# State bias added to the transposed state on GpSimd instead of by TensorE products, and weight centring moved one message round later

**Profiler page.** How to read it: one execution, slowest core, us unless ns; L and a number is a source line. 1 busy time by engine, 2 the same in 40 slices (tenths; PEclk the granted TensorE clock), 3 DMA queues, 4 the chain that set the end, 5 groups by cost and what they waited for, 6 DMA issues and landing times.

```text
span 106.4 us, 3094 instructions; the slowest of 8 cores (106.3 to 106.4 us)
## 1 busy us (share of the span) xinstructions
PE 98.1 (92%) x930; PEld 58.6 (55%) x930; DVE 76.2 (72%) x255; ACT 67.2 (63%) x165; POOL 33.1 (31%) x44
## 2 busy tenths in 40 slices
PE   2999999999987997998999989999999999999980
PEld 1448798978865843445765543654444343355440
DVE  1279446938969979899998879975796884325851
ACT  4294894757859767794167877606668566758600
POOL 6542520020030252555618004520500021714540
PEclk9999999999999999999999999999999999999999
DMA  1898499910000000000000000000000000000011
GB/s 40 134 254 290 117 254 218 236 50 0 0 0 0 6 0 3 0 9 0 0 6 3 0 3 0 6 0 6 0 0 0 0 0 6 6 0 6 0 49 49
DMA packets 1760, 4.67 MB, mean 44 GB/s; under 512 B 208, under 2 KB 976, under 8 KB 1616
## 3 DMA queue, kind: packets, MB, share of 16 engines
q1 hardware_dynamic: 1744, 4.47, 16.6%
HBM read 4.21 MB, written 0.26 MB: 42 GB/s over the span
## 4 chain that ended last, share of the span: by engine, by line
PE 78%; issue 6%; DVE 6%; POOL 3%; ACT 3%; POOLq 1%; DVEq 0%; ACTq 0%
PE PS L409 74%; POOL rstd_u L1673 2%; DVE probs L1456 1%; PE PS L765 1%; POOLq L109 1%; POOL yacc L1731 1%; DVE g L1326 1%; ACT square L932 1%; PE PS L432 1%; DVE h_res L1394 1%; DVE ytmp L1568 1%; ACT gring L932 1%; ACT pre L932 1%; PE PS L441 1%; DVE idle L1203 0%
## 5 line engine op out<-in xcount | busy, mean ns | idle before, releaser
L932 ACT ACTIVATE gring<-PS,late 128x512 f32<-128x512 f32 x36 | 23.1, 684 | 9.9 <-PE PS L409 9.9
L409 PE MATMUL PS<-gring,late 128*64 128x512 f32 x72 | 18.7, 598 | 0.0
L409 PE MATMUL PS<-idle 128*128 128x512 f16 (+1 forms) x47 | 13.3, 416 | 1.9 <-DVE idle L1203 1.9
L409 PE MATMUL PS<-xs,w_hi 128*64 128x512 f16 x72 | 14.3, 384 | 0.3 <-ACT gring L932 0.2
L409 PE MATMUL PS<-xs,w_lo 128*64 128x512 f16 x72 | 14.1, 379 | 0.0
L1673 POOL TENSOR_TENSOR rstd_u<-ve_u,minus_half 128x1 f32<-128x1 f32 x4 | 3.0, 757 | 20.9 <-ACT square L932 20.9
L409 PEld LDWEIGHTS PS<-xs,w_hi 128*64 128x64 f16 x72 | 4.6, 108 | 8.6 <-issue 7.3
L409 PEld LDWEIGHTS PS<-idle 128*128 128x128 f16 x47 | 4.9, 111 | 6.5 <-issue 4.5
L1549 DVE COPY mb<-PS 128x512 f32<-128x512 f32 x7 | 4.7, 685 | 5.1 <-PE PS L409 5.1
L1721 POOL TENSOR_TENSOR probs<-probs,decays 128x512 f32<-128x512 f32 x4 | 5.2, 1294 | 9.5 <-ACT probs L932 9.5
L1456 DVE TENSOR_TENSOR probs<-PS,decays 128x512 f32<-128x512 f32 x12 | 7.7, 678 | 0.5 <-PE PS L409 0.5
(11 more groups left out here) (236 smaller groups left out, 233.9 us busy)
## 6 DMA issues: line engine op xcount, KB each, us to landing
w_raw<-in_w SPq DMA_DIRECT2D x2, 576.0 KB, 8.2
late<-in_w SPq DMA_DIRECT2D x1, 619.5 KB, 11.6
tw<-in_towerw SPq DMA_DIRECT2D x1, 608.0 KB, 6.6
ids_sb<-in_ids SPq DMA_DIRECT2D x1, 512.0 KB, 7.6
wa<-in_attnw SPq DMA_DIRECT2D x1, 470.0 KB, 4.9
tw<-in_towerw SPq DMA_DIRECT2D x1, 256.0 KB, 4.8
cst<-in_consts SPq DMA_DIRECT2D x1, 242.0 KB, 6.8
sm<-in_small SPq DMA_DIRECT2D x1, 148.0 KB, 3.3
```

What stands on the lines that cost most here:

```text
L409: return nc.tensor.matmul(o, lhsT, rhs, start=start, stop=stop, skip_group_check=True)
L932: return nc.scalar.activation(o, i, f, **kw)
```

**Starting point.**

- median of 3 runs: 108.05 us
- profiled execution: 107.98 us, span 106.4 us (cores 106.3 to 106.4)
- busy: PE, PEld: 98.1 us (92%), 58.6 us (55%)
- busy: DVE, ACT, POOL: 76.2 us (72%), 67.2 us (63%), 33.1 us (31%)
- granted TensorE clock: 0.995 to 1.0 on all cores
- chain that ended last: PE 78%, issue 6%, DVE 6%, POOL 3%, ACT 3%

**Computes.**

```python
h = emb[chunks] + pos
local = h + _mlp2(_ln(h, lln_g, lln_b), lw1, lb1, lw2, lb2)
hmsg = local.mean(axis=2) @ pool_w + pool_b
for _ in range(3):                                   # message rounds
    nbr = hmsg[:, idx]                               # this chunk and the 4 before it
    msgs = _mlp2(concat(self, nbr), msg_w1, msg_b1, msg_w2, msg_b2)
    agg = (msgs * valid).sum(axis=2) / count
    upd = _mlp2(concat(hmsg, agg), upd_w1, upd_b1, upd_w2, upd_b2)
    hmsg = _ln(hmsg + upd, mln_g, mln_b)
bc = hmsg @ bc_w + bc_b
logits = _ln(local + bc, fln_g, fln_b) @ head_w
h = logits + attention(_layernorm(logits))           # w_qkv, w_proj
h = h + ffn(_layernorm(h))                           # shared and routed experts
```

**Patch.** In rounds 0 and 1, GpSimd now adds the bias column to the state (hT_ub), and both products that bring the state into the new one read hT_ub. The two products with ub_bc and the small product that centred the bias are gone, and so is the column centred_ub. The large half of the attention weight centring moves from round 1 to just ahead of round 2, the small half behind the first product of round 2; their splits on ScalarE and VectorE move with them, and splits of the expert weights take their places.

```diff
 TensorE
             def late_constants():
-                mm(PS[:, B_ROW, 2:3], center, ub_bc[:, 0:1])
                 mm(PS[:, B_ROW, 3:4], tw[:, T_BC:T_BC + P], beta).then_inc(s("small_mm"), 1)
...
-            pe.wait_ge(s("const_read"), 4)
+            pe.wait_ge(s("const_read"), 3)
             for r in range(ROUNDS - 1):
-                mm(PS[:, B_ROW, 0:DT], ub_bc[:, :], center, stop=False)
                 if r == 1:
                     update_map_product()
-                    centre_attention_weights(0)
                     pe.wait_ge(s("h_ready"), 2)
                 else:
                     pe.wait_ge(s("bx_ready"), 1)
                 mm(PS[:, B_AGG, 0:NCHUNK], tw[:, T_UA:T_UA + P], hT[:, :], stop=False)
-                mm(PS[:, B_ROW, 0:DT], hT[:, :], center, start=False, stop=False)
+                pe.wait_ge(s("h_ub"), r + 1)
+                mm(PS[:, B_ROW, 0:DT], hT_ub, center, stop=False)
                 if r == 0:
                     update_weights()
                     local_table(0)
                 aggregate(r)
-                mm(PS[:, B_NBR, ROWS_T], center, hT[:, :], stop=False)
+                mm(PS[:, B_NBR, ROWS_T], center, hT_ub, stop=False)
...
-            centre_attention_weights(1)
+            centre_attention_weights(0)
             pe.wait_ge(s("h_ready"), 3)
             mm(PS[:, B_AGG, 0:NCHUNK], tw[:, T_UA:T_UA + P], hT[:, :], stop=False)
+            centre_attention_weights(1)
             aggregate(2)
 ScalarE
             lag_gelus(1)
-            act.wait_ge(s("wa_centred"), 1)
-            a(wa_hi[:, 0:W_CUT], centred(0), ACT.Copy, scale=SW).then_inc(s("wa_high"), 1)
             w1_high(0)
+            w1_high(1)
             update_gelu(1)
-            w1_high(1)
+            w1_high(2)
             state_square(1, B_ROW, 0)
             local_top(2)
             self_copy(1)
             local_top(3)
-            w1_high(2)
+            w1_high(3)
             lag_gelus(2)
+            act.wait_ge(s("wa_centred"), 1)
+            a(wa_hi[:, 0:W_CUT], centred(0), ACT.Copy, scale=SW).then_inc(s("wa_high"), 1)
             act.wait_ge(s("wa_centred"), 2)
             a(wa_hi[:, W_CUT:W_P], centred(W_CUT), ACT.Copy, scale=SW)
             a(wa_hi[:, W_R:W_END], wa[:, W_R:W_END], ACT.Copy, scale=SW).then_inc(s("wa_high"), 1)
-            w1_high(3)
+            update_gelu(2)
             w1_high(4)
-            update_gelu(2)
-            w1_high(5)
             state_square(2, state_row_bank(0), 0)
             state_square(3, state_row_bank(1), 1)
+            w1_high(5)
 VectorE
-            ch.step(v.tensor_scalar(ub_bc[:, :], tb[:, B_U2:B_U2 + 1].broadcast_to([P, P]), tb[:, B_MB:B_MB + 1], None, ALU.add))
+            tt(ub_col[:, :], tb[:, B_U2:B_U2 + 1], tb[:, B_MB:B_MB + 1], ALU.add).then_inc(s("ub_ready"), 1)
...
-            v.tensor_copy(centred_ub, PS[:, B_ROW, 2:3]).then_inc(s("const_read"), 1)
...
-            dve.wait_ge(s("const_read"), 4)
+            dve.wait_ge(s("const_read"), 3)
             v.tensor_scalar(locdb[:, :, :, :], locd[:, :, :, :], locb2[:, 1:2], None, ALU.add
                             ).then_inc(s("locdb_ready"), 1)
...
-                v.tensor_scalar(xg, PS[:, B_NBR, ROWS_T], centred_ub, tb[:, B_MG:B_MG + 1], ALU.add, ALU.mult
+                v.tensor_scalar(xg, PS[:, B_NBR, ROWS_T], tb[:, B_MG:B_MG + 1], None, ALU.mult
                                 ).then_inc(s("xg_ready"), 1)
...
             w1_low(0)
-            dve.wait_ge(s("wa_high"), 1)
-            v.scalar_tensor_tensor(wa_lo[:, 0:W_CUT], centred(0), SW, wa_hi[:, 0:W_CUT], ALU.mult, ALU.subtract)
+            w1_low(1)
             transposed_state(1)
-            w1_low(1)
+            w1_low(2)
             neighbours_copy(1)
             next_state(2)
             dve.wait_ge(s("h_ready"), 3)
-            v.tensor_scalar(hT_ub, hT[:, :], ub_bc[:, 0:1], None, ALU.add).then_inc(s("h_ready"), 1)
+            v.tensor_scalar(hT_ub, hT[:, :], ub_col[:, :], None, ALU.add).then_inc(s("h_ready"), 1)
             local_rest(2)
             local_rest(3)
+            dve.wait_ge(s("wa_high"), 1)
+            v.scalar_tensor_tensor(wa_lo[:, 0:W_CUT], centred(0), SW, wa_hi[:, 0:W_CUT], ALU.mult, ALU.subtract)
...
-            for k in range(2, W1_CHUNKS - 1):
+            for k in range(3, W1_CHUNKS - 1):
                 w1_low(k)
 GpSimd
             for r in range(ROUNDS):
+                if r < ROUNDS - 1:
+                    pool.wait_ge(s("ub_ready"), 1)
+                    pool.wait_ge(s("h_ready"), r + 1)
+                    g.tensor_scalar(hT_ub, hT[:, :], ub_col[:, :], None, ALU.add).then_inc(s("h_ub"), 1)
                 power("u", r + 1, slice(0, 1))
```

More of the change, by code:

```diff
@@ L168, in build @@
         w2u = sb("w2u", [P, DT])
-        ub_bc = sb("ub_bc", [P, P])
+        ub_col = sb("ub_col", [P, 1])
         u2c = sb("u2c", [P, DT])
@@ L176, in build @@
         pre = sb("pre", [P, LAGS, NCHUNK])
-        state_consts = sb("state_consts", [P, 4])
-        updb1_all, msgb1_all, centred_ub, pool_b = (state_consts[:, k:k + 1] for k in range(4))
+        state_consts = sb("state_consts", [P, 3])
+        updb1_all, msgb1_all, pool_b = (state_consts[:, k:k + 1] for k in range(3))
         self_raw, nbr_raw, xg, hT_ub = (htab[:, k, :] for k in range(4))
```

**Estimate beforehand.** It took the message rounds' short hand-overs between TensorE, ScalarE and VectorE as the bound, round 0 being TensorE's. 108.05 less 0.15 (round 0), with 0 for rounds 1 and 2, gives 107.90; small waits of 0.05 make 107.95 us, range 107.7 to 108.35.

**After the run.** Run time stayed within half a per cent, up by 0.26%.

| | before | changed |
|---|---|---|
| median | 108.05 us | 108.36 us (108.29 to 108.51) |
| ratio | | 1.0026, 95% interval 1.0017 to 1.0036 |
| span of the profiled core | 106.4 us | 106.8 us |
| PE busy | 98.1 us, 930 records | 97.7 us, 924 records |
| DVE, ACT, POOL busy | 76.2, 67.2, 33.1 us | 75.7, 67.3, 35.1 us |

A forecast was written before the change was run, and what follows sets the result against it.

The forecast's parts named there:

- GpSimd's first sum takes 0.46 us and ends near 18.45: Round 0: sum begins 0.1 us after the state at 17.85, done before TensorE needs it at 18.85; no wait.
- its strongest rival: Round 0: locdb pass (0.75 us) covers GpSimd's sum, landing 19.25; aggregation 0.2 us later, time 108.3 us; slower given 0.27.
- 0.15 us gained in round 0 by the removed product: Round 0, TensorE: bias product holds some 0.2 us; lag 3, scaled only at 20.52, limits the gain to 0.15 us.
- Nothing gained and nothing lost in round 1: Round 1 loses bias product and centring, but later lags start at 26.74 behind VectorE's scalings; counted 0.
- The centring fits into TensorE's gap of round 2: Round 2, TensorE: large centring replaces the small one; 0.54 us more go into a 0.62 us gap; counted 0.
- The later weight split costs nothing, being ahead of a wait for GpSimd: Round 2, VectorE: the split ends about 0.1 us later, ahead of a wait for GpSimd; counted 0.

**Why the prediction was wrong.**

The prediction was 107.95 us, a little faster; the kernel takes 108.36 us against 108.05, ratio 1.0026 (1.0017 to 1.0036). It moved the other way, and the time lies just above the range, which ended at 108.35.

**The main cause: GpSimd's state bias sum was held by a VectorE pass, and TensorE waited for it.** The sum takes over from a TensorE product of some 0.2 us. VectorE's pass over locdb (a tensor_scalar that adds the bias for the local tables, 1024 elements per partition, 0.75 us) starts at 17.90, the sum 0.09 us later; the sum lasts 1.13 us and ends 0.47 us after the end of that pass. TensorE, which could have taken its result at about 18.93 (its products follow each other by 0.23 us, and the last one ahead started at 18.70), started at 19.27, and the update gelu of round 0 (ScalarE's pass over the summed lags) came 0.19 us later against hT, the state, than before. With only the locdb pass cut to 128 elements and the rest moved behind the lag scalings, the sum took 0.66 us, the wait was gone, the gelu came 0.25 us earlier, and the time fell from a ratio of 1.0026 to 1.0006 (0.9998 to 1.0015), which is no longer told from the kernel before. With the bias sum alone, and the centring where it was, the ratio was 1.0018 (1.0008 to 1.0028), and both update gelus were as late as with both parts.

Beside this stands a rule of the Trainium skill, in the page SBUF — State Buffer, section "Who interferes with whom": GpSimd has for its ports VectorE's second pair, that pair is an exclusive lock, and the engine that starts second is blocked until the other's instruction ends. The page counts among the holders passes in a two-port mode, which tensor_scalar can enter, and passes with two SBUF inputs against a GpSimd operation that reads SBUF. The traces agree: the locdb pass is a tensor_scalar and w_lo (the low halves of the expert weights, split off on VectorE) has two SBUF inputs, and GpSimd's passes end 0.41 to 0.48 us after them, while the copy out of PSUM that ran beside the power of round 2 did not lengthen it further (the power of round 1, with no copy beside it, ends 0.41 to 0.43 us after its w_lo pass). In one point the trace goes further than the order of starts. In the changed kernel two w_lo passes run back to back from 36.37 to 37.38 us. The power of round 2 starts at 36.66, during the first of them, and still is held until the second ends.

Step by step:

- *GpSimd's first sum takes 0.46 us and ends near 18.45, and TensorE comes for it at 18.85: no wait, "unless VectorE disturbs it"*: this is the step that failed. The sum took 1.13 us and ended at 19.12. Its 0.46 us came from another GpSimd pass over 128x128; what this sum takes with no VectorE pass beside it no run shows, and the shortest measured was 0.66 us. The pass that held it was in the profile, and the removal of a small product and a copy moved it ahead, from 18.21 to 17.90, right in front of the sum. The prediction named this as its strongest rival, with the sum landing at 19.25 and the aggregation 0.2 us late. The aggregation's first load came at 20.18 for 20.02. What should have been the likeliest case was taken as the exception, though GpSimd's one-column power (the inverse root of the variance), with 0.92 us beside a VectorE split and 0.56 us beside an idle VectorE, had shown the effect.
- *0.15 us gained in round 0 by the removed product, with the scaling of lag 3 as the limit*: mis-sized, and by another wait. With the hold shortened the gain is 0.06 us. The aggregation's start moved by 0.23 us, but its third load, the first for lag 1, waits for VectorE's scaling of lag 1, which ended at 20.15 there, and started at 20.27, 0.12 us after it. In the kernel before that scaling ended at 20.12 and the load started at 20.29, 0.17 us after it, so there was room for 0.05 us and no more. Lag 3, at which the prediction looked, comes later and had 0.1 us of room (scaled at 20.52, loaded at 20.74, and 0.12 us for the hand-over).
- *Nothing gained and nothing lost in round 1*: right in the gain. With the centring moved and the bias products kept, TensorE's product with the update weights started 0.56 us earlier, and the update gelu at the same 10.52 us after hT. The loss was missed: the GpSimd sum took 0.75 us beside VectorE's five lag sums and ended at 26.34, and the change lost 0.06 us more by this round's update gelu, 0.03 of it in this round's own aggregation. That is about the 0.05 us that the rival's total of 108.3 leaves for it (108.3 less 108.05 less 0.2).
- *The centring fits into TensorE's gap of round 2*: right; with only the centring moved, the product behind it started at 32.22 us for 32.20.
- *The later weight split costs nothing, being ahead of a wait for GpSimd*: wrong, and the second cause. VectorE did wait for GpSimd there, but GpSimd waited for VectorE's own filling passes, the w_lo splits. They ended at 37.38 for 37.07, of which 0.13 us is the longer split and 0.18 us the delay of the rounds before, and the power ended 0.42 us after them in both kernels. With the centring move alone the token rows (VectorE's pass g, which waits for the power) came 0.14 us later, ratio 1.0009 (1.0000 to 1.0018). With one filling pass of 0.54 us taken from ahead of the power, and all else as in the changed kernel, the power took 0.67 us for 1.14, and the ratio fell from 1.0026 to 0.9986 (0.9978 to 0.9995). That shows the cause and not the price: it takes away 0.47 us of hold, where the change had added 0.13, since the power was held in the kernel before, too (1.01 us).

The two losses add up: at the token rows 0.22 us with the bias sum alone, 0.14 us with the centring alone and 0.35 us with both; in time 0.18%, 0.09% and 0.26%, each to about 0.1%.

**What to carry to other kernels.**

Before a small step on a critical hand-over goes to GpSimd, look at which VectorE passes run from its start on: where one is a long pass with two SBUF inputs, or a tensor_scalar from SBUF to SBUF, count GpSimd's time from the end of that pass (here 0.41 to 0.48 us), not from its operand. Filling work on VectorE in the shadow of a GpSimd step is not free; a chunk of 0.54 us that ran there was worth about 0.43 us once moved. And an idle gap that "waits for GpSimd" must be followed one step further, to what GpSimd itself was held by.

**What the runs showed that was not expected.**

- Behind a long VectorE pass the end of the GpSimd pass trails by a constant, however long the hold. For the sum it is 0.47 us in the changed kernel, 0.47 us with the locdb pass cut short, 0.48 us with the sum alone and 0.48 us with the split chunk moved. For the round 2 power it is 0.42 us in the kernel before, 0.42 in the changed one, 0.41 with the centring alone and 0.42 with the chunk moved, whether the whole pass lasted 0.67 us or 1.14. No row marks the hold: it stands inside GpSimd's busy time, so of the 2.0 us that GpSimd's busy time grew, between 0.47 us (1.13 less the 0.66 measured beside the short pass) and 0.66 us (17.99 to 18.65) in round 0 is waiting.
- A power takes 0.56 us beside an idle VectorE and ends 0.41 to 0.42 us after a hold. So some 0.15 us of it passes before or during the hold, and only the rest has to be counted behind it.
- VectorE hardly paid: its five lag sums beside the GpSimd sum of round 1 took 1.43 us for 1.40. There the GpSimd sum finished while the series was still running, though each of these passes has two SBUF inputs, too, while the power was held through two w_lo passes in a row. What lets it in between short passes and not between long ones stays open.
